# Maxima out of the score products, half-precision attention terms, weight halves two pieces back, and a reordered opening

### Which function is being tuned?

```python
h = rms_norm(rms_norm(emb[ids]) * norm_w @ proj.T)
x = layernorm(h)                          # attention, causal, sequence of 2048
y = softmax(mask(q(x) @ k(x).T / sqrt(32))) @ v(x)
h = h + y @ Wo + bo
x = layernorm(h)                          # feed-forward
r = sum(top_k(x @ gate, 2)) * (x @ expert)
s = square(relu(x @ up)) @ down           # 512 -> 2048 -> 512
h = h + layernorm(s + r) * gamma + beta
```

### What was edited?

- The maxima of group a are no longer split and multiplied into the scores (except for group 0). They are transposed in float32, copied to `mcol`, written to DRAM, and each pair's two rows are spread over 128 partitions by a DMA into one of four `stage` buffers; GpSimd forms log count minus maximum there, and VectorE adds the score to it.
- ScalarE takes two exponentials of each pair, one to float16 (`ph`, high) and one in float32 in place; GpSimd subtracts them for the low half. `attend` uses float16 halves of the weights and of the values. Group 0 keeps float32.
- The halves of weight piece p go to the place of piece p - 2: one scaled copy on ScalarE, one subtraction on VectorE. Before, a piece was scaled into `tmpw` (ScalarE or VectorE), copied (ScalarE) and subtracted (GpSimd).
- The finished rows are made on VectorE by two operations, not on ScalarE and GpSimd.
- The opening has another order: fewer filler products, the first two attends after all eight scores, the counts of the later tokens inside group 0.

```diff
-WARM_UP = 10
+WARM_UP = 2
+COUNT_UNIT = 16.0
 # SP
+            def write_max(a):
+                sp.wait_ge(s_mtc, a + 1)
+                sp.dma_start(tok_max[a], mcol[:, :]).then_inc(s_mw, 16)
+                sp.wait_ge(s_mw, 16 * a)
+            def spread_max(i, a):
+                sp.wait_ge(s_att, 1)
+                need(sp, s_pl, (a - 1) * PAIRS + i + 1 - STAGES)
+                sp.dma_start(stage[:, i % STAGES], tok_max[a, 2 * i:2 * i + 2].partition_broadcast(P)).then_inc(
+                    s_mp[i % STAGES], 16)
...
 # GpSimd
-            def piece_low(p):
-                raw, high, low, col = pieces[p]
-                pool.wait_ge(s_whi, p + 1)
-                nc.gpsimd.tensor_tensor(low, tmpw[:, p % 2], high, ALU.subtract).then_inc(s_wlo, 1)
+            def count_minus_max(i, a):
+                n = (a - 1) * PAIRS + i
+                pool.wait_ge(s_mp[i % STAGES], 16 * (n // STAGES + 1))
+                nc.gpsimd.tensor_tensor(stage[:, i % STAGES], lnc[:, a * GT:(a + 1) * GT].unsqueeze(1).broadcast_to(
+                    [P, 2, GT]), stage[:, i % STAGES], ALU.subtract).then_inc(s_xm, 1)
+            def low_weights(i, a):
+                pool.wait_ge(s_exp, a * PAIRS + i + 1)
+                pr = slice(2 * (i % 4), 2 * (i % 4) + 2)
+                nc.gpsimd.tensor_tensor(ph[:, 1, pr, :], stage[:, i % STAGES], ph[:, 0, pr, :],
+                                        ALU.subtract).then_inc(s_pl, 1)
...
+                    if i == 0 and more:
+                        low_weights(0, a)
+                        low_weights(1, a)
+                        count_minus_max(4, a)
+                    if i == 1 and more:
+                        low_weights(2, a)
+                        count_minus_max(5, a)
+                        low_weights(3, a)
+                        count_minus_max(6, a)
...
 # ScalarE
             def exps(i, a):
...
-                pr = prob[:, i // 4, 2 * (i % 4):2 * (i % 4) + 2, :]
+                act.wait_ge(s_att, a * 2 + i // 4)
+                pr = stage[:, i % STAGES]
+                nc.scalar.activation(ph[:, 0, 2 * (i % 4):2 * (i % 4) + 2, :], pr, ACT.Exp)
                 nc.scalar.activation(pr, pr, ACT.Exp).then_inc(s_exp, 1)
...
+            def piece_high(p):
+                raw, place, col = pieces[p]
                 need(act, s_wlo, p - 1)
+                copy(halves(p)[:, :, 0], raw, scl[:, col:col + 1]).then_inc(s_whi, 1)
 # VectorE
+            def piece_low(p):
+                raw, place, col = pieces[p]
+                dve.wait_ge(s_whi, p + 1)
+                nc.vector.scalar_tensor_tensor(halves(p)[:, :, 1], raw, scl[:, col:col + 1], halves(p)[:, :, 0], ALU.mult,
+                                               ALU.subtract).then_inc(s_wlo, 1)
+            def finish_scaled(j, g):
+                nc.vector.scalar_tensor_tensor(y[:, j], y[:, j], mvy[:, j, 0:1], gam[:, :], ALU.subtract,
+                                               ALU.mult).then_inc(s_zg, 1)
+            def finish(j, g):
...
+                nc.vector.scalar_tensor_tensor(fin[:, j], y[:, j], rsy[:, j:j + 1], h1b[:, g % 2, j], ALU.mult,
+                                               ALU.add).then_inc(s_fin, 1)
...
-            counts_done(2)
-            counts_done(3)
-            distinct(4, SEQ // P, y[:, 0])
...
+                    if g == 0 and i < 3:
+                        distinct(4 * i + 4, 4 * i + 8, y[:, 0])
+                    if g == 0 and i in (1, 2):
+                        counts_done(i + 1)
 # TensorE
-            keep_busy(psS, 10)
...
-            keep_busy(psS, 16)
+            keep_busy(psS, 6)
...
             def max_rows_turned(a, ps=psX):
...
-                    last = mm(ps[:, j * P:(j + 1) * P], mhl[:, slot, :], identh[:, :], start=True, stop=True)
+                    last = nc.tensor.transpose(ps[0:HEADS, j * P:(j + 1) * P], mrow[:, slot, :], ident[:, :])
             def score(i, a, ps=psS):
...
-                    last = mm(dst, selm[:, h, :], mT[:, a % 2, :], start=False, stop=True)
+                    if a == 0:
+                        last = mm(dst, selm[:, h, :], mT[:, :], start=False, stop=True)
...
+            def attend(q, a, pa=psA, pz=psZ):
+                pe.wait_ge(s_pl, (a - 1) * PAIRS + 4 * q + 4)
+                for c in range(2):
+                    for b in range(2):
+                        for h in range(4):
+                            mm_z = mm(pz[HD * h:HD * (h + 1), c * GT:(c + 1) * GT], one_h[:, :], ph[:, b, 4 * c + h, :],
+                                      start=b == 0, stop=b == 1)
+                mm_z.then_inc(s_zs, 1)
+                for c in range(2):
+                    for b, v in SPLIT:
+                        for h in range(4):
+                            head = (8 * q + 4 * c + h) * HD
+                            mm_a = mm(pa[HD * h:HD * (h + 1), c * GT:(c + 1) * GT], val_hl[:, v, head:head + HD],
+                                      ph[:, b, 4 * c + h, :], start=b == 0 and v == 0, stop=b == 1)
...
```

More of the change, by code:

```diff
@@ L29 @@
 MROWS = 2 * HEADS
+STAGES = 4
 TOP = 14
@@ L67, in tower @@
         lnc = sb("lnc", [P, SEQ], F32)
[L68 to L71, removed]
+        mT = sb("mT", [P, GT], F16)
+        mcol = sb("mcol", [HEADS, GT], F32)
+        stage = sb("stage", [P, STAGES, 2, GT], F32)
+        ph = sb("ph", [P, 2, PAIRS, GT], F16)
+        val_hl = sb("val_hl", [P, 2, DM], F16)
         yt_hl = sb("yt_hl", [P, 2, KC, GT], F16)
@@ L96, in tower @@
         wk_sb = dn_blk[:, 8:12]
-        pflat = prob[:, :, :, :].rearrange("p b h t -> p (b h t)")
-        wv_sb = pflat[:, 0:KC * DM].rearrange("p (k n) -> p k n", k=KC)
-        cmx = pflat[:, KC * DM:2 * KC * DM]
+        wv_sb = ph[:, :, :, :].rearrange("p b h t -> p (b h t)").bitcast(F32).rearrange("p (k n) -> p k n", k=KC)
+        cmx = stage[:, :, :, :].rearrange("p s h t -> p (s h t)")
         cm_rh = cmx.rearrange("p (r h) -> p r h", h=HEADS)
@@ L112, in tower, with first_terms @@
         scrap = h1[:, 1]
+        second_half = ph[:, :, :, :].rearrange("p b h t -> p (b h t)").bitcast(F32).rearrange(
+            "p (s h t) -> p s h t", s=STAGES, h=2)
+        def first_terms(i):
+            return stage[:, i] if i < STAGES else second_half[:, i - STAGES]
+        selm = sq_hl[:, :, :, :].rearrange("p r a n -> p (r a n)")[:, 0:HEADS * P].rearrange("p (h r) -> p h r", h=HEADS)
+        val = h1b[:, 0, 0]
         desc_i = h1b[:, :, :, :].rearrange("p a j n -> p (a j n)").bitcast(I32)
@@ L245, in tower, with halves, wo_w, ex_w @@
         EARLY = 6
[L246 to L249, removed]
+        WO_PIECES = (0, 1)
+        UP_PIECES = ((2, 3), (4, 5), (11, 13), (15, 17))
+        EX_PIECES = (7, 9)
+        DN_PIECES = (6, 8, 10, 12, 14, 16, 18, 19)
+        spare_hl = tmpw[:, :, :, :].rearrange("p s b n -> p (s b n)").bitcast(F16).rearrange(
+            "p (s b a n) -> p s b a n", s=2, b=2, a=2)
+        def halves(p):
+            return spare_hl[:, p] if p < 2 else pieces[p - 2][1]
+        def wo_w(k, h):
+            return halves(WO_PIECES[k // 2])[:, k % 2, h]
+        def ex_w(k, h):
+            return halves(EX_PIECES[k // 2])[:, k % 2, h]
+        def dn_w(k, h):
+            return halves(DN_PIECES[k // 2])[:, k % 2, h]
+        def up_w(k, q, h, w):
+            return halves(UP_PIECES[q][k // 2])[:, k % 2, h, w]
         def unit_pieces(i):
@@ L292, in store @@
                 sp.dma_start(out[g * GT + j * P:g * GT + (j + 1) * P, :], src).then_inc(s_out[j], 16)
-            for g in range(GROUPS - 1):
-                for j in range(TILES):
-                    sp.wait_ge(s_fin, g * TILES + j + 1)
-                    store(j, g, fin[:, j])
+            def write_max(a):
[7 more added lines that the diff above has]
+                    s_mp[i % STAGES], 16)
+            write_max(1)
+            for i in range(4):
+                spread_max(i, 1)
+            for g in range(GROUPS - 1):
+                a = g + 1
+                for i in range(4, PAIRS):
+                    spread_max(i, a)
+                if g > 0:
+                    for j in range(TILES):
+                        sp.wait_ge(s_fin, (g - 1) * TILES + j + 1)
+                        store(j, g - 1, fin[:, j])
+                if a + 1 < GROUPS:
+                    write_max(a + 1)
+                    for i in range(4):
+                        spread_max(i, a + 1)
+            for j in range(TILES):
+                sp.wait_ge(s_fin, (GROUPS - 2) * TILES + j + 1)
+                store(j, GROUPS - 2, fin[:, j])
             for j in range(TILES):
@@ L321, in _ @@
             nc.gpsimd.memset(zeros[:, :], 0.0).then_inc(s_con, 1)
-            nc.gpsimd.memset(mhl[:, :, :], 0.0).then_inc(s_mz, 1)
-            nc.gpsimd.memset(selm[:, :, :], 0.0).then_inc(s_sel, 1)
+            nc.gpsimd.iota(desc_i, [[-1, SEQ]], base=SEQ, channel_multiplier=0).then_inc(s_iot, 1)
             def rsqrt(dst, src, n):
@@ L379, in _ @@
```

(165 more changed lines are left out.)

217 lines of the change are left out of this document (88 added, 129 removed).

### What did one profiled run look like?

One profiled execution on the slowest core, in us unless ns is written; L12 is line 12 of the kernel. 1 busy time (PEld: TensorE's weight loads), 2 busy tenths in 40 slices (PEclk: granted clock), 3 DMA queues, 4 the chain that ended last, 5 costly groups with the idle time before them and its releaser, 6 DMA issues.

```text
span 598.7 us, 10196 instructions
## 1 busy us (share of the span) xinstructions
PE 560.3 (94%) x4236; PEld 362.5 (61%) x4236; DVE 294.5 (49%) x622; ACT 254.2 (42%) x402; POOL 178.8 (30%) x165
## 2 busy tenths in 40 slices
PE   7877578798999999999999999999999999999994
PEld 5634446554676567665766576666665676567662
DVE  6865578645554346424543455334542553344214
ACT  3556634654354324532354235423642354323321
POOL 4315355576334031502241133213300322022101
PEclk9978897979999999999999999999999999999998
DMA  8958001000011001100100010001000100000000
GB/s 282 406 188 322 1 2 38 1 1 1 1 37 38 1 1 35 38 2 1 36 37 2 1 36 36 2 1 36 19 19 1 36 2 36 1 1 1 36 1 35
DMA packets 11984, 26.50 MB, mean 44 GB/s; under 512 B 2082, under 2 KB 2338, under 8 KB 11299
## 3 DMA queue, kind: packets, MB, share of 16 engines
q1 hardware_dynamic: 9570, 20.48, 9.4%
q0 software_dynamic: 1792, 4.33, 2.6%
q10 hardware_dynamic: 576, 1.05, 0.5%
HBM read 20.35 MB, written 5.51 MB: 43 GB/s over the span
## 4 chain that ended last, share of the span: by engine, by line
PE 82%; DVE 9%; ACT 4%; issue 2%; POOL 2%; DVEq 0%; POOLq 0%; ACTq 0%
PE bank L1167 26%; PE bank L1182 26%; PE bank L1201 6%; PE bank L1138 6%; PE bank L1107 4%; PE bank L1123 2%; PE bank L1129 2%; PE bank L1108 2%; PE bank L1009 1%; PE bank L996 1%; DVE tmpw L893 1%; POOL up_raw L346 1%; PE bank L1073 1%; DVE lnc L703 1%; PE bank L1013 1%
## 5 line engine op out<-in xcount | busy, mean ns | idle before, releaser
L1167 PE MATMUL bank<-xt,up_raw 128*128 128x256 f16 x1536 | 180.3, 275 | 0.0
L1182 PE MATMUL bank<-dn_raw,sq_hl 128*128 128x512 f16 x768 | 178.4, 383 | 0.1
L1167 PEld LDWEIGHTS bank<-xt,up_raw 128*128 128x128 f16 x1536 | 150.7, 99 | 24.2 <-issue 2.9
L1182 PEld LDWEIGHTS bank<-dn_raw,sq_hl 128*128 128x128 f16 x768 | 75.0, 98 | 86.9 <-issue 5.7
L858 DVE TENSOR_TENSOR sq_hl<-sqr,sq_hl 128x512 f16<-128x512 f32 x64 | 45.8, 716 | 125.8 <-ACT sq_hl L444 125.8
L554 ACT ACTIVATE relu<-bank 128x512 f32<-128x512 f32 x64 | 38.2, 597 | 145.2 <-PE bank L1167 145.1
L792 DVE SCALAR_TENSOR_TENSOR prob<-bank,inv,lnc 128x512 f32<-128x512 f32 x64 | 47.4, 748 | 62.4 <-PE bank L1108 62.4
L527 ACT ACTIVATE prob<-prob 128x512 f32<-128x512 f32 x64 | 39.9, 628 | 83.5 <-DVE prob L792 83.4
L351 POOL TENSOR_TENSOR yt_hl<-yn,yt_hl 128x512 f16<-128x512 f32 x14 | 16.6, 1187 | 130.3 <-ACT yt_hl L444 130.3
L1107 PE MATMUL bank<-oht,sc_hl 128*128 128x256 f16 x256 | 46.2, 277 | 1.9 <-DVE prob L792 1.3
L1138 PE MATMUL bank<-wo_raw,yt_hl 128*128 128x512 f16 x192 | 44.0, 379 | 1.5 <-POOL yt_hl L351 1.5
(11 more groups left out here) (211 smaller groups left out, 621.7 us busy)
## 6 DMA issues: line engine op xcount, KB each, us to landing
up_raw<-in_up SPq DMA_DIRECT2D x4, 1024.0 KB, 16.0
dn_raw<-in_down SPq DMA_DIRECT2D x2, 2048.0 KB, 14.8
out_rows<-fin SPq DMA_DIRECT2D x14, 256.0 KB, 2.0
ex_raw<-in_proj_t ACTq DMA_DIRECT2D x4, 256.0 KB, 5.2
dn_raw<-in_wq SPq DMA_DIRECT2D x1, 1024.0 KB, 8.7
dn_raw<-in_wk SPq DMA_DIRECT2D x1, 1024.0 KB, 12.8
prob<-in_wv SPq DMA_DIRECT2D x1, 1024.0 KB, 14.4
wo_raw<-in_wo SPq DMA_DIRECT2D x1, 1024.0 KB, 19.2
```

What stands on the lines that cost most here:

```text
L1167: last = mm(psU[n % 2][:, half_ * GT:(half_ + 1) * GT], up_hl[:, k, c // 4, h, w], xt[:, g % 2, b, k, :], start=k == 0 and h == b, stop=k ...
L1182: last = mm(psY[j][:, :], sq_hl[:, n % RING, h, t], dn_hl[:, 2 * i + half_, b], start=i == 0 and half_ == 0 and h == b, stop=i == UNITS - ...
```

### How long did it take before?

| what | value |
|---|---|
| time, median of 3 runs (lowest to highest) | 600.79 us (599.38 to 600.9) |
| the profiled execution: time, span | 600.83 us, 598.7 us |
| mean granted TensorE clock | 0.973 |
| TensorE busy | 560.3 us (94%) |
| VectorE busy | 294.5 us (49%) |
| ScalarE busy | 254.2 us (42%) |
| GpSimd busy | 178.8 us (30%) |
| the chain that ended last, by engine | PE 82%, DVE 9%, ACT 4%, issue 2%, POOL 2% |
| first gate product of group 1 (end of group 0) | at 163.65 us |

### Did it help?

The kernel now needs 2.7% less time.

| kernel | time, median (lowest to highest) | ratio to before, 95% interval |
|---|---|---|
| before | 600.40 us (599.38 to 600.90, 4 runs) | 1 |
| changed | 584.92 us (580.70 to 586.54, 4 runs) | 0.9733 [0.9676, 0.9791] |

The change makes the kernel 15.5 us faster, 2.7%, against 34 us forecast; 584.92 us lies above the range given (555 to 583). The profiled execution took 583.58 us with a span of 581.6 us, 17.1 us under the span of before.

A forecast was written before the change was run, and what follows sets the result against it. The prediction took always-busy TensorE to bound the middle of the kernel. From 600.8 us it took 23 us for seven groups and 11 us for the opening and first group, giving about 567 us, 8 in 10 between 555 and 583.

The forecast's parts named there:

- 3.3 us per group off TensorE's list: Middle groups: score pairs lose their selm products (1.8 us per group) and two attends save 0.75 us each; 23 us over seven.
- the estimate of 1.1 us for an attend: Each attend: 40 half-precision products, four side by side, take about 1.1 us in place of 1.00 + 0.86 us.
- nothing new would make TensorE wait in the middle: Middle groups: TensorE is always busy, so a saving counts only if its list shortens and no new wait appears.
- GpSimd's new chain: Between exponentials and attends: 6 us late per group would cost 42 us, about 609 us; slower by over 0.3% given 0.05.
- the step on group 0: Group 0: TensorE's list 3.3 us shorter, plus 1 us as GpSimd's piece steps go, though weight halves still pace it.
- The opening was to become 10 us shorter: Opening: filler, low halves and counts leave the chain, less new VectorE operations and a shorter filler; 10 us taken.
- 4.88 us of filler products: Opening: the chain before the change holds 4.88 us of filler products, counted as a saving.
- 4.01 us of low halves on GpSimd: Opening: the chain before the change holds 4.01 us of low halves on GpSimd, counted as a saving.
- 3.5 us of counts: Opening: three batches of counts, about 1.17 us each, leave its chain and run inside the first group.
- some 2.4 us for new operations on VectorE and a shorter filler: Opening: new VectorE operations and the remaining shorter filler stand against the savings, leaving 10 us.

### Why was the prediction right in direction and more than twice too large?

The main cause of the gain is what was forecast: TensorE has fewer products in the groups where it was never idle. With as much work put back on TensorE, as repeated products, the changed kernel takes 598.75 us, 0.9978 of the time before, so 13.8 of the 15.5 us come from there. In the profiles groups 1 to 6 are 13.4 us longer with it, as long as before the change.

34 us were forecast. In the profiles 17.1 us came, and nearly all of the rest went in four places: 2.4 us in the size of the list and 4.0 us in new waits in groups 1 to 6, 6.0 us in group 0, and 4.1 us in the opening.

- The forecast took 3.3 us per group off TensorE's list. The list became 2.9 us shorter: a score pair takes 0.44 us in place of 0.66 us, an attend in the middle 1.20 us in place of 1.87 us, and the float32 transposes of the maxima, which the sum left out, 0.1 us more. Without waits a group takes 59.9 us where it took 62.9 us. The mechanism was right, and the estimate of 1.1 us for an attend of 40 half-precision products (in place of 32 in float32), four side by side, was near: 1.20 us. The Trainium skill, "TensorEngine Tiling (Array Packing)", Theoretical Speedup, gives up to four times for a dimension of 32 or less. The trace agrees: 40 products in 1.20 us are 0.030 us each, against 0.11 us for a full-width one.
- The forecast said that nothing new would make TensorE wait in the middle unless GpSimd's new chain ran late. That chain did not: in groups 1 to 6 no wait ends with GpSimd or a DMA. What the forecast overlooked is VectorE, which was only 49% busy. The two last operations on the finished rows came to VectorE ahead of the normalisation, and the next score addition stands behind both; TensorE waited 4.0 us in six groups. With those operations moved behind the normalisation 0.4 us of waits were left and the kernel took 579.60 us.
- The largest single miss is the step on group 0, and it failed in its mechanism: the group was to become 3.3 us shorter by TensorE's shorter list and 1 us more as GpSimd's steps on the weight pieces fall away, though the weight halves still pace it. It became 1.7 us longer, for the subtractions that came to VectorE in place of GpSimd's steps were left out of that sum. VectorE's busy time there grew from 46.2 to 52.6 us: the weight pieces cost 20.5 us (15 subtractions, most of 1.28 us) where they cost 16.1 us (14 scalings of 0.74 to 2.28 us), and three small subtractions of the counts 3.3 us where one took 0.2 us. The subtractions stand in program order ahead of score additions; TensorE waited up to 5.24 us and then ran a down product at a granted clock near 1.2 GHz (0.53 of full speed; 5.03 us against 2.75 us). With the subtractions cut to 8 columns the kernel took 571.24 us, with 9.2 us less in group 0 and 3.4 us less ahead of it. That kernel leaves out the low halves: it shows what the subtractions cost in all, not against the scalings of before. The new place of the counts is not the cause: their comparisons took about 3.4 us of VectorE in this stretch before as well, and with them put back ahead of the first score addition the stretch took 76.9 us, against 76.7 us.
- How much the shorter list is worth in group 0 is open. With the products put back the group took 79.5 us in one profile, 2.8 us more than in the changed kernel's; but the medians of all runs differ by 13.8 us, of which groups 1 to 6 take 13.4 us. Open too is ScalarE's part: VectorE was idle for 2.48 us ahead of the longest wait, until ScalarE's square was there, and no run took the weight copies off ScalarE.
- The opening was to become 10 us shorter: 4.88 us of filler products, 4.01 us of low halves on GpSimd and 3.5 us of counts, less some 2.4 us for new operations on VectorE and a shorter filler. The first gate product of group 0 came 5.9 us earlier, a miss of 4.1 us, and three of these terms were wrong. The filler held up less than its length: in the kernel before, the product behind it needs the split maxima, and these were ready at 50.40 us (start us, us, engine, line, operation):
```profile
50.17 0.23 DVE L785 SCALAR_TENSOR_TENSOR mhl<-mrow,scl,mhl 128x16 f16<-128x16 f32 x1
```
The filler ended at 53.67 us, so 3.3 us could be won at most; and with the filler put back in the changed kernel the first score came 0.9 us later and group 0 no later (82.1 us, against 82.6 us). The counts stood behind that first gate product before as well, so they could not bring it forward. The first score addition of group 0 did come 9.3 us earlier (86.95 us, before 96.29 us), but 5.1 us of that were gone by the start of group 1, and with the counts back in their old place the kernel took 584.33 us, no different. The new operations cost more than allowed: with VectorE's subtractions cut to 8 columns group 0 started 3.4 us earlier. Which part of the new order brought the 5.9 us that came was not taken apart.
- Fewer filler products did lower the granted clock in the opening (0.66 from 35 to 55 us, before 0.83), but that is not where the time went: with the filler back the clock was 0.83 and the time 586.03 us.

### What carries over to other kernels?

A shorter list on the engine that is always busy comes back in the time, less the new waits: over groups 1 to 6 TensorE's list became 17.4 us shorter and 13.4 us came back, and 17.7 us once the waits were taken away. The other 4.0 us show that work moved to an engine that is half idle is not free if it stands in that engine's program ahead of an operation on which the busy engine waits. So read the order of the receiving engine's list unit by unit, not its busy share, and put the moved work behind the operation that the next product needs. In a stretch where the busy engine already waits, price the waits first: here group 0 became 1.7 us longer although TensorE had less to do in it.

### What did the runs show of the hardware?

A VectorE operation with both operands in SBUF was slowed when GpSimd computed, and one of the same form with an operand in PSUM was not. The first of the two operations on the finished rows and, below, the score addition in the changed kernel (duration ns min/median/max, first and last start us, forms):
```profile
L971 DVE SCALAR_TENSOR_TENSOR y<-y,mvy,gam x14: 737/1639/1751, 172.4 to 535.0; 128x512 f32<-128x512 f32 x14
```
```profile
L873 DVE SCALAR_TENSOR_TENSOR stage<-bank,inv,stage x56: 736/742/752, 86.9 to 490.4; 128x512 f32<-128x512 f32 x56
```
Both are of one form and size; the first has 737 ns at best and 1639 ns in the median, while the addition, whose score comes from PSUM, never takes over 752 ns. In the timeline the eleven of the first that took over 1.6 us each began while a GpSimd instruction ran, and the three that took 737 to 747 ns did not. A small subtraction of the counts, on four elements per partition, took 1.15 us in group 0, where GpSimd was at work as it began; with the counts put back ahead of group 0's first addition it took 0.16 us. The Trainium skill, "GPSIMD Engine Reference", Key points, states that GpSimd shares its SBUF interfaces with VectorE and contends with VectorE instructions that have two SBUF inputs. The trace agrees, by the two rows above. No run here took GpSimd's work away alone.
